# Attention with one key head: two max units in every loop step, the reciprocal in four column pieces

## The edit

Every step after `FIRST_PACE` now has two units, where steps 3, 7 and 9 had 0, 3 and 3. The reciprocal is taken in four pieces of 128 columns at the starts of steps 2 to 5, the scaling moves from the end of step 3 to the start of step 6, and the split from step 5 to 7. The first denominator sum of a group moves from step 7 to 8. Where a step has more than two slots (steps 0 to 9 of group 0, and step 12 with the turned maxima), those beyond the last two stand in mid step: a unit behind the first two score tiles, the turned maxima ahead of the last two.

```diff
--- before.py
+++ after.py
@@ -60,14 +60,18 @@
 PV_OLD = {0: [14], 1: [15]}
 PV_NEW = {3: [0, 1], **{c: [c - 2] for c in range(4, KC)}}
 TOTAL_OLD = {0: [4], 2: [5]}
-TOTAL_NEW = {7: [0], 9: [1], 12: [2], 15: [3]}
-PACE = [2, 2, 2, 0, 2, 2, 2, 3, 2, 3, 2, 2, 2, 2, 2, 2]
+TOTAL_NEW = {8: [0], 9: [1], 12: [2], 15: [3]}
+PACE = [2] * KC
 FIRST_PACE = [3, 3, 3, 3, 3, 3, 3, 3, 3, 3, 2]
 MAX_END = 10
 TURN_STEP = 12
 TAKE_STEP = 2
-SCALE_STEP = 3
-SPLIT_STEP = 5
+INVERT_STEPS = [2, 3, 4, 5]
+SCALE_STEP = 6
+SPLIT_STEP = 7
+PIECES = len(INVERT_STEPS)
+PIECE = QB // PIECES
+LATE_SLOTS = 2
 assert sum(PACE) == UNITS and sum(FIRST_PACE) == UNITS and len(FIRST_PACE) == MAX_END + 1
 
 
@@ -710,12 +714,13 @@
             span(dve, 1, 2, NQB + 1, slots_a, start=-1)
 
 
-            def invert(g):
+            def invert(g, i):
+                part = den_ps[:, i * PIECE:(i + 1) * PIECE]
                 dve.wait_ge(den_done, (g + 1) * SUMS)
-                nc.vector.reciprocal(den_ps[:], den_ps[:]).then_inc(den_inv, 1)
+                nc.vector.reciprocal(part, part).then_inc(den_inv, 1)
 
             def scale_att(g):
-                dve.wait_ge(den_inv, g + 1)
+                dve.wait_ge(den_inv, PIECES * (g + 1))
                 dve.wait_ge(o_taken, g + 1)
                 nc.vector.tensor_tensor(den_ps[:], den_ps[:], o_sb[:], ALU.mult).then_inc(att_whole, 1)
 
@@ -732,14 +737,14 @@
             for g in range(NG):
                 for c in range(KC):
                     n = FIRST_SLOT[g, c]
-                    if g > 0 and c == TAKE_STEP:
-                        invert(g - 1)
+                    if g > 0 and c in INVERT_STEPS:
+                        invert(g - 1, INVERT_STEPS.index(c))
+                    if g > 0 and c == SCALE_STEP:
+                        scale_att(g - 1)
                     if g > 0 and c == SPLIT_STEP:
                         split_att(g - 1)
                     for i, (to, k) in enumerate(SLOTS[g, c]):
                         reduce_slot(n + i, to, k)
-                    if g > 0 and c == SCALE_STEP:
-                        scale_att(g - 1)
                     if c == MAX_END and g + 1 < NG:
                         negate(g + 1, n + len(SLOTS[g, c]))
                     if g == NG - 1 and c in SUM_ENDS[1::2]:
@@ -753,7 +758,8 @@
                 for u in range(4):
                     s = 4 * j + u
                     if isinstance(s, int) and s == LAST_SLOT:
-                        invert(NG - 1)
+                        for i in range(PIECES):
+                            invert(NG - 1, i)
                         scale_att(NG - 1)
                     if isinstance(s, int) and s == LAST_SLOT + 1:
                         split_att(NG - 1)
@@ -921,8 +927,13 @@
                 for c in range(KC):
                     if c == 0:
                         pe.wait_ge(m_filled, 32 * (g + 1))
+                    slots = [(FIRST_SLOT[g, c] + i, to, k) for i, (to, k) in enumerate(SLOTS[g, c])]
+                    late = len(slots) - LATE_SLOTS
                     scores(g, c, 0)
                     scores(g, c, 1)
+                    for n, to, k in slots[:late] if late > 0 else []:
+                        if k is not None:
+                            fill_slot(n, to, k)
                     for k in PV_OLD.get(c, []):
                         if g > 0:
                             weighted_sum(g - 1, k)
@@ -933,10 +944,13 @@
                             total(g - 1, i)
                     for i in TOTAL_NEW.get(c, []):
                         total(g, i)
+                    for n, to, k in slots[:late] if late > 0 else []:
+                        if k is None:
+                            fill_slot(n, to, k)
                     scores(g, c, 2)
                     scores(g, c, 3)
-                    for i, (to, k) in enumerate(SLOTS[g, c]):
-                        fill_slot(FIRST_SLOT[g, c] + i, to, k)
+                    for n, to, k in slots[late:] if late > 0 else slots:
+                        fill_slot(n, to, k)
 
             for chunks in PV_OLD.values():
                 for k in chunks:
```

## The program it belongs to

```python
def attn(x, w_attn, w_out):                 # x: (1, 2048, 512), 16 heads of 32, all float32
    q, k, v = split(x @ w_attn.T, [512, 544])       # 16 query heads, one key and one value head
    q, k = rotary(q), rotary(k)
    scores = einsum('bhqd,bkd->bhqk', q, k) * 32 ** -0.5
    out = einsum('bhqk,bkd->bhqd', softmax(scores), v)
    return out @ w_out.T

x = x + layernorm(attn(layernorm(x)))
x = x + layernorm(einsum('bsi,oi->bso', layernorm(x), weight * scale_weight[:, None]) + bias)
```

## The kernel as it stood

| | |
|---|---|
| time, median of 3 runs | 1180.42 us (1179.42 to 1181.01) |
| profiled execution: time, span | 1181.31 us, 1179.5 us |
| busy over the span | PE 1096.3 us (93%), DVE 842.5 us (71%), POOL 788.8 us (67%), ACT 677.0 us (57%) |
| between 300 and 1040 us (740 us) | PE 707.34 us, DVE 522.60 us, ACT 457.35 us, POOL 577.08 us busy; granted clock 1.00 |
| transposes of the maxima of two groups in a row | at 600.08 and 658.55 us, 58.47 us apart |

### One profiled run, no edit

One profiled execution on the slowest core, in us unless ns is written; L12 is line 12 of the kernel. 1 busy time (PEld: TensorE's weight loads), 2 busy tenths in 40 slices (PEclk: granted clock), 3 DMA queues, 4 the chain that ended last, 5 costly groups with the idle time before them and its releaser, 6 DMA issues.

```text
span 1179.5 us, 15863 instructions
## 1 busy us (share of the span) xinstructions
PE 1096.3 (93%) x5856; PEld 581.7 (49%) x5856; DVE 842.5 (71%) x1002; ACT 677.0 (57%) x1241; POOL 788.8 (67%) x231
## 2 busy tenths in 40 slices
PE   6999689999999999999999999999999999898996
PEld 5984334444444444444444444444444444236884
DVE  6989566767676767677777677777777777237775
ACT  5540345656565656565656656565656565684664
POOL 2351356878787868696969686868787878761443
PEclk9995599999999999999999999999999999999999
DMA  4250000000000000000010101010101000016541
GB/s 141 74 151 1 1 1 13 16 13 16 17 12 19 10 17 12 23 6 23 6 27 1 27 3 28 1 28 1 28 1 28 1 1 1 1 38 183 165 140 53
DMA packets 36469, 39.15 MB, mean 33 GB/s; under 512 B 5040, under 2 KB 22064, under 8 KB 36400
## 3 DMA queue, kind: packets, MB, share of 16 engines
q1 hardware_dynamic: 36400, 38.23, 11.2%
HBM read 12.78 MB, written 4.19 MB: 14 GB/s over the span
## 4 chain that ended last, share of the span: by engine, by line
PE 83%; DVE 9%; issue 4%; ACT 2%; POOL 1%; DMA 1%; SPq 0%; POOLq 0%; DVEq 0%; ACTq 0%
PE s_ps L888 25%; PE o_ps L897 21%; PE mx_ps L816 18%; PE mx_ps L803 8%; PE den_ps L908 7%; DVE max_part L663 4%; DVE max_part L642 3%; ACT probs L578 1%; PE mx_ps L888 1%; PE s_ps L793 1%; POOL o_t L476 1%; PE o_ps L793 1%; DMA x_in<-x 1%; DVE neg_hi L658 0%; DVE neg_lo L660 0%
## 5 line engine op out<-in xcount | busy, mean ns | idle before, releaser
L578 ACT ACTIVATE probs<-s_ps 128x512 f32<-128x512 f32 x960 | 521.0, 594 | 357.5 <-PE s_ps L888 355.7
L663 DVE TENSOR_REDUCE max_part<-mx_ps 128x1 f32<-128x1024 f32 x480 | 562.6, 1216 | 228.4 <-PE mx_ps L816 227.9
L324 POOL TENSOR_TENSOR chunk_sum<-probs 128x2048 f32<-128x2048 f32 x93 | 426.5, 4586 | 250.9 <-ACT probs L578 236.9
L888 PE MATMUL s_ps<-q_op,k_op 98*128 98x512 f32 x980 | 352.8, 439 | 13.6 <-ACT probs L578 10.2
L816 PE MATMUL mx_ps<-k_op,q_op 96*128 96x512 f32 x1004 | 300.1, 415 | 36.3 <-DVE max_part L663 31.4
L888 PEld LDWEIGHTS s_ps<-q_op,k_op 98*128 98x128 f32 x980 | 166.7, 189 | 283.2 <-ACT probs L578 259.1
L329 POOL TENSOR_TENSOR chunk_sum<-chunk_sum,probs 128x2048 f32<-128x2048 f32 x62 | 283.3, 4570 | 6.9 <-ACT probs L578 1.2
L897 PE MATMUL o_ps<-probs,v_sb 128*32 128x512 f32 x2048 | 271.2, 607 | 0.8 <-ACT o_sb L544 0.7
L816 PEld LDWEIGHTS mx_ps<-k_op,q_op 96*128 96x128 f32 x1004 | 188.6, 195 | 110.1 <-DVE max_part L663 48.6
L908 PE MATMUL den_ps<-chunk_sum,ones 128*32 128x512 f32 x768 | 100.3, 594 | 0.5 <-DVE chunk_sum L324 0.5
L897 PEld LDWEIGHTS o_ps<-probs,v_sb 128*32 128x32 f32 x2048 | 42.1, 108 | 78.7 <-issue 75.5
(11 more groups left out here) (78 smaller groups left out, 738.3 us busy)
## 6 DMA issues: line engine op xcount, KB each, us to landing
q_op<-q_hi SPq DMA_DIRECT2D x128, 64.0 KB, 2.0
x_in<-x SPq DMA_DIRECT2D x16, 256.0 KB, 2.7
q_op<-q_lo SPq DMA_DIRECT2D x64, 64.0 KB, 2.0
att_t<-q_hi SPq DMA_DIRECT2D x16, 256.0 KB, 3.3
att_t<-q_lo SPq DMA_DIRECT2D x16, 256.0 KB, 3.5
xe_in<-x SPq DMA_DIRECT2D x16, 256.0 KB, 2.9
out<-o_t SPq DMA_DIRECT2D x16, 256.0 KB, 2.4
wqkv<-w_qkv_t SPq DMA_DIRECT2D x4, 288.0 KB, 5.3
```

The costliest lines, as they stand in the source:

```text
L324: first = on.tensor_tensor(at, probs[:, ring[0], :], probs[:, ring[1], :], ALU.add)
L578: nc.scalar.activation(probs[:, n % PRING, i * QB:(i + 1) * QB], s_ps[:, i % 2, :], ACT.Exp, scale=SCALE).then_inc(exp_done, 1)
L663: nc.vector.tensor_reduce(part_of(g, k), slot_room(n), AX.X, ALU.max).then_inc(slot_emptied, 1)
L888: nc.tensor.matmul(dst, k_op[:, c * P:(c + 1) * P], q_op[:, b, h, :], start=True, stop=True).then_inc(qk_done, 1)
```

## Expected

TensorE was taken to set the loop's time. From 1180.4 us, 34 us for the full groups and 4 us for group 0 came off and 2 us of costs were added: 1144 us, range 1138 to 1156.

## On the chip

The changed kernel takes 1120.95 us (median of 4 runs, 1120.26 to 1122.28) against 1180.39 us of before (1179.42 to 1181.01).

What follows compares the result with a forecast made beforehand.

Steps and rivals of the forecast that it cites:

- the loop's gain: In the 14 full groups of 58.47 us, nearly all of 4.1% waiting comes back: 34 us.
- the row of waits: TensorE between 300 and 1040 us: about 31 us of waits, for max-unit reduces, an exponential and the turned maxima.
- stalls for a third unit: In steps with three units, the third waits 0.86 us for the first's reduce; gone with two units everywhere.
- empty step: Step with two weighted sums and no units: most of 7.1 us waiting for an exponential; units there give ScalarE time.
- Group 0 was sized at 4 us: Group 0, still three units a step: moving one unit to mid step gains 4 us.
- ten waits of 0.86 us: Group 0: ten waits of about 0.86 us each stand where one unit moves to mid step.
- VectorE's three reduces of 1.22 us a step: Group 0: VectorE needs 3 x 1.22 = 3.65 us a step, so the gain is counted as only 4 us.
- VectorE keeps up: Steps 2 to 5: VectorE lags 0.2 to 0.3 us a step; TensorE just does not wait; 1 us in all.
- The rival: Reciprocal of 128 columns costs nearly 3.36 us, like 512; 14 groups grow some 7 us each, about 1245 us; slower 0.03.
- the cost at the end: Last group, VectorE's chunk sums ahead of the later scaling, and the divided reciprocal at the end: cost 1 us.

Runs made afterwards that it cites:

- a kernel with 700 of 700 us busy: Changed kernel with one unit moved from step 9 to step 15, its third unit between weighted sum and denominator sum: 1132.15 us (ratio 0.9578).
- the kernel with the stall put into step 15: Changed kernel with one unit moved from step 9 to step 15, where the third unit stands at the end of the step: 1143.73 us (ratio 0.9673).

## Looking back

### Why the prediction was wrong: right causes, sized by their idle time alone

**The main cause of the measured outcome.** The change took 59.4 us off 1180.4 us because max units no longer stand where TensorE has to stop for them. Between the transposes of groups 0 and 14 it shortened the kernel by 49.9 us, some 3.6 us in each of 14 groups. With only the old distribution of units and the old place of the turn put back, the kernel took 1171.31 us, and this stretch was 817.36 us long, as before (817.39), against 767.47 us with the change.

**The step that failed: sizing the loop's gain by the row of waits.** The forecast added up TensorE's idle time, 2.4 us a group or 34 us, and called it all that could come back. The idle time did go (34.0 to 0.45 us), but the busy time fell too, by 16.3 us, for the same matmuls at the same granted clock of 1.00. A group lost 3.62 us. By the chain of waits two stalls for a third unit are 2 x 1.09 us of that (2 x 0.86 idle), an empty step 0.93 us (0.45 idle) and the turned maxima 0.53 us (0.23 idle).

A third unit's stall lengthens the chain of its units by 1.13 us, of which the profile calls 0.86 us idle. Of the other 0.27 us, 0.16 is the end of the matmul ahead of the wait, whose record is 0.39 us long and whose end the next one, 0.23 us later, covers in a stream; 0.11 is the first matmul behind the wait, which the second follows after 0.34 us and not 0.23. The two scores behind the stall give 0.04 us back. One stall a group put back at a place where it could be measured by itself made a group 1.55 us longer: 0.46 us for the unit and 1.09 for the stall, with 0.86 us of idle time. With the reciprocal taken whole, two short stalls of 0.57 us idle in all made a group 1.03 us longer.

The Trainium skill, page "TensorE: Matmul & The Clock Gate", sections "Step-by-step: what each phase is for" and "Single matmul latency", says that the drain of a matmul is hidden only behind a following one; from its formulas, which are for bf16, a warm matmul of 512 columns takes an estimated 379 ns alone against 216 ns in a stream. The trace agrees for the matmul ahead of the wait: a record of 0.39 us, against 0.23 us from start to start in the stream.

**The empty step.** The forecast gave the wait for an exponential in the step without units (step 3) its idle 0.45 us. In fact that step had room for both units at no cost: two scores, two units and two scores take 2.10 us after the change, and the four scores alone took 2.11 us before. So the two units that left steps 7 and 9 saved those steps 1.55 us each, 0.46 of it their own work, and cost nothing where they went. The converse was measured: a kernel with one unit less in step 9 gained nothing in that step, the unit and the scores behind it taking 1.44 us with one unit as with two.

**Group 0 was sized at 4 us and gave 12.** At its transpose the changed kernel is 12.7 us ahead, and 12.0 us when the place of the transpose in its step is allowed for. The forecast took ten waits of 0.86 us, bounded by VectorE's three reduces of 1.22 us a step, and left the clock out. From the end of the two weighted sums of step 3 to the end of the denominator sum in step 12, at a granted clock of 1.00 but for the first us of the kernel before, the chain went from 41.6 us (149.08 to 190.65) to 36.9 us (141.74 to 178.63): 4.7 us, near the forecast 4. The miss is ahead of that. Up to those two sums the chain was 5.8 us shorter (19.94 to 14.11 us), and they took 1.85 instead of 3.57 us. There the granted clock stood at 0.50 until shortly before 150 us in the kernel before, and left it in the slice from 130 us after the change. With group 0's third unit back at the end of the step 10.95 us went again, and the clock stayed at 0.50 until the slice from 145 us: the place of the unit brings the clock back earlier. How much of the 5.8 us is clock and how much fewer stalls was not separated, and the other 1.1 us between 10.95 and 12.0 was not tried by itself. Nor was the bound VectorE's: at full clock a step still takes 4.17 us, more than three reduces, since the unit in mid step waits for the reduce of the unit two slots before it (a row of 8 waits, 2.6 us). That the steps at full clock came out near the forecast is thus in part luck.

**Right: VectorE keeps up.** The forecast had it fall behind by 0.2 to 0.3 us a step in steps 2 to 5 and TensorE just not wait, with 1 us in all for it. In all full groups TensorE has no wait for it. A piece of the reciprocal took 0.95 us, not 0.88, and this still fitted. The rival, a piece of 128 columns as dear as one of 512, is refuted by the mean times: 951 ns against 3355 ns. The pieces are needed: with the whole reciprocal the kernel took 1137.22 us.

**Right in kind, and twice the size: the cost at the end.** Forecast was 1 us for the last group and the divided reciprocal behind it, and from the last transpose to the end the kernel lost 2.2 us. All of it is the last group: from that transpose to the start of the last weighted sum it took 53.5 us before and 55.8 after, and 53.5 again with the steps of the last group alone set back, where the 1.8 us wait of the denominator sum for VectorE's split was gone too. The divided reciprocal cost 0.03 us. In the whole kernel 2 us do not show clearly: the times, 1119.78 against 1120.95 us, have overlapping intervals.

### What to carry to other kernels

Size a stall of TensorE by the chain of waits, as the length of the stretch with it minus the length of the same work without it, and not by the idle time: here a stop of 0.86 us idle cost 1.1 us, and the four stops a group cost 50 us where they showed 34 us as idle. Before moving work, look for steps where an engine goes at the pace of another: two units cost nothing there, while a third one in a step that had two cost 0.46 us and its stall. A busy share of 100% does not say that TensorE does as much as it can, since a kernel with 700 of 700 us busy was 9.5 us slower than another with the same matmuls.

### What the runs showed of the hardware that was not expected

- A pair of 512-column matmuls that stands alone between matmuls of another kind costs more than in a row. One unit between the weighted sum and the denominator sum took 0.79 us of the chain and not 0.46. The transpose of the maxima, put between the denominator sum and the scores, cost next to nothing: 0.21 + 0.47 us, where the scores alone take 0.66 us.
- TensorE's granted clock came back to 1.00 at different times in group 0. It stayed at 0.50 up to 145 us in the kernel with group 0's third unit at the end, where TensorE was busy 4.27 and 4.41 of 5 us in the slices from 130 and 135 us; in the changed kernel it rose in the slice from 130 us, and in the kernel with the stall put into step 15, which is the same in these steps, only in the one from 135 us (0.50, then 0.92). This last difference is one between runs and cost 0.6 us: from the first scores to the first weighted sums the chain took 14.68 us there (125.56 to 140.24) and 14.11 in the changed kernel. A high busy time did not go with a high clock: from 95 to 115 us, in the kernel before, TensorE counts as busy for 5.00 of each 5 us, in 10 matmuls, and the clock stayed at 0.50.
- A reciprocal of 128x128 in PSUM took 951 ns and one of 128x512 took 3355 ns. That is 2404 ns for 384 columns, 6.3 ns a column, and so about 0.15 us fixed for each piece.
